# Attended product as 2x2 blocks in seven products, both energy triangles through DRAM, x and x2 transposed by DMA, the linear layer as a stage of its own

## The diff under test

The energy is still computed as its lower triangle, in units of up to four blocks, but each unit is stored to a DRAM scratch, and its blocks off the diagonal are transposed on TensorE and stored there too. The attended product takes two row tiles at a time from the scratch: the blocks of odd and even column tiles, with the two halves of the 1024 columns, form 2x2 block matrices, which are multiplied with seven products of half the depth in place of eight; sums of blocks are made ahead on GpSimd. The sums of the exponentials are made from a second, transposed load of the scratch. The attended rows go through another DRAM scratch (`x1_mem`), and the linear layer runs after the last attended tile. x and x2 are transposed by the DMA engines from their f16 halves. The loop over the batch entries is unrolled, and the transposed weights are kept in DRAM for the second entry.

```diff
+    e_mem = nc.dram_tensor("e_mem", (NB * NT, P, NT, P), F32).ap()
+    x1_mem = nc.dram_tensor("x1_mem", (NB * NT, P, D), F32).ap()
+    wf_mem = nc.dram_tensor("wf_mem", (NK, P, D), F32).ap()
+    w_mem = nc.dram_tensor("w_mem", (NB, P, 2, NK, D), F16).ap()
 # SyncE
+            def turn_x(b, t):
...
+                for s, half_done in ((0, xh_done), (1, xl_done)):
+                    sp.wait_ge(half_done, g + 1)
+                    sp.dma_start_transpose(xt(b, t)[:, 0, s, :, :], halves(t, s)).then_inc(xt_dma[t % 4], DMA)
+            def store_unit(b, u):
...
+                sp.dma_start(e_mem[b * NT + 4 * c:b * NT + 4 * c + n, :, j, :].rearrange("i p n -> p i n"), ...)
+            def store_turned(b, u):
...
+                sp.dma_start(e_mem[b * NT + j, :, 4 * c:4 * c + n, :], tstage[v % 2]...)
+            def load_strips(b, p):
...
+                for i in range(2):
+                    sp.dma_start(strip(pp, i), e_mem[b * NT + 2 * p + i].rearrange("p j n -> p (j n)")).then_inc(strip_dma[pp % 2], DMA)
+            def load_nat(g):
...
+                sp.dma_start(nat, e_mem[b * NT:(b + 1) * NT, :, t, :].rearrange("j p n -> p j n")).then_inc(nat_dma, DMA)
+            def turn_x2(g):
...
+                    sp.dma_start_transpose(f_turned(b, t)[:, s, :, :], f_split(b, t)[:, s, :]).then_inc(x2t_dma[g % 3], DMA)
 # TensorE
-                for k in range(NK):
-                    tr = nc.tensor.transpose(ps_xt[t][:, k * P:(k + 1) * P], xs[t % 2][:, k * P:(k + 1) * P], ident[:, :])
-                for k in range(NK):
-                    tr = nc.tensor.transpose(ps_c[:, k * P:(k + 1) * P], att[:, k * P:(k + 1) * P], ident[:, :])
-                    for q in range(h * HT, (h + 1) * HT):
-                        j = NT - 1 - q if q < HT else q - HT
-                        for c in range(2):
-                            mm = product(ps_b[:, c * BANK:(c + 1) * BANK], [pt[:, u, q, :] for u in range(2)],
-                                         [z[:, j, c * BANK:(c + 1) * BANK] for z in (x_high, x_low)], q == 0, q == NT - 1)
+            def turn_unit(b, u):
...
+                for i in range(beside(u)):
+                    tr = nc.tensor.transpose(bank(3)[:, i * P:(i + 1) * P], estage[ub % 3][:, i * P:(i + 1) * P], ident[:, :])
+            def attend(pp, k):
...
+                pe.wait_ge(h_done, n + 1)
+                pe.wait_ge(l_done, n + 1)
...
+                for q in range(NP):                      # NP = 8
+                    mm = product(ps, [ring(n)[:, s, q * P:(q + 1) * P] for s in range(2)], [right(k, q, s) for s in range(2)],
+                                 q == 0, q == NP - 1)
+            for b in range(NB):
+                for kind, n in order[b]:
...
+                for p in range(NP):
+                    for k in range(7):
+                        attend(b * NP + p, k)
...
+                for i in range(NT):
+                    feed_forward(b * NT + i)
 # VectorE, attended stage; evacuate(pp, k) adds one PSUM bank into f32 rows, 8 additions for a pair
+                for p in range(NP):
+                    for k in range(7):
+                        if k == 0 and p:
+                            evacuate(pp - 1, 6)
+                        if k >= 2:
+                            evacuate(pp, k - 1)
+                        if p < NP - 1 or k < 4:
+                            low(7 * pp + k + 3)
+                        if k == 0:
+                            if p:
+                                residual(g - 1)
+                                attended(g - 2)
...
+                        if k == 1 and p:
+                            residual(g - 2)
+                        if k == 2 and p + 1 < NP:
+                            less_minimum(pp + 1)
...
+                        if k == 6:
...
+                            attended(g + 1)
 # GpSimd, sums of blocks of one pair
+            def sums_first(pp):
...
+                nc.gpsimd.tensor_tensor(s1(pp), a_block(pp, 1, 0), a_block(pp, 1, 1), ALU.add).then_inc(sum_done, 1)
+                nc.gpsimd.tensor_tensor(a_block(pp, 1, 0), a_block(pp, 0, 0), a_block(pp, 1, 0), ALU.subtract).then_inc(sum_done, 1)
+            def sum_second(pp):
+                nc.gpsimd.tensor_tensor(a_block(pp, 0, 0), s1(pp), a_block(pp, 0, 0), ALU.subtract).then_inc(sum_done, 1)
+            def sum_fourth(pp):
...
+                nc.gpsimd.tensor_tensor(a_block(pp, 0, 1), a_block(pp, 0, 1), a_block(pp, 0, 0), ALU.subtract).then_inc(sum_done, 1)
```

More of the change, by code:

```diff
@@ L35 @@
 LN14 = 9.704060527839234
-XS = 1024.0
+XS = 256.0
+XF = 1024.0
 WS = 64.0
@@ L78, in sem @@
             return ctx.enter_context(nc.semaphore(name))
[L83 to L93, removed]
@@ L96, in sandwich @@
[L96 to L105, removed]
@@ L106, in sandwich @@
[L106 to L117, removed]
+        vmem = sb("vmem", [P, NP, 14 * KB16], F16)
@@ L159, in sandwich @@
[L159 to L196, removed]
+        banks = ctx.enter_context(nc.psum_tensor("banks", [P, 8 * BANK], F32))
@@ L200, in sandwich, with bank, pv_bank, left_factor @@
+        def bank(n, count=1):
+            return banks[:, n * BANK:(n + count) * BANK]
+        def pv_bank(n):
+            return bank(5 + n % (7 * NP) % 3)
+        def left_factor(n):
+            pp, k = n // 7, n % 7
+            return s1(pp) if k == 5 else a_block(pp, k in (3, 4), k in (2, 4, 6))
+        def f_bank(g, c):
+            return 4 + 2 * (g % 2) + c
         x_dma = [sem(f"x_dma{n}") for n in range(4)]
+        xt_dma = [sem(f"xt_dma{n}") for n in range(4)]
         x_stats = sem("x_stats")
-        x_norm = sem("x_norm")
+        x_small = sem("x_small")
@@ L247, in sandwich @@
+        pv_ps = sem("pv_ps")
+        evac_act = sem("evac_act")
+        evac_dve = sem("evac_dve")
+        nat_dma = sem("nat_dma")
+        esum_done = sem("esum_done")
+        rinv_done = sem("rinv_done")
+        coef_done = sem("coef_done")
+        raw_dma = [sem(f"raw_dma{n}") for n in range(4)]
+        att_done = sem("att_done")
+        a_stats = sem("a_stats")
+        a_small = sem("a_small")
         x1_done = sem("x1_done")
         x1_stats = sem("x1_stats")
-        x1_norm = sem("x1_norm")
+        x1_small = sem("x1_small")
@@ L274, in sandwich, with place, uses, stored @@
         const_step = sem("const_step")
[L275 to L288, removed]
-        XN, AN, RN, YN = range(4)
[L292 to L298, removed]
+        XN, AN, RN, YN = range(4)
+        def place(g):
+            return g ^ 1
+        def uses(g, n):
+            return g // n + 1
+        def stored(which, n, count):
+            return [(which[s], DMA * ((count - s + n - 1) // n)) for s in range(n) if count > s]
         block_of = ctx.enter_context(nc.Block())
@@ L315, in _, with store_out, step_t @@
+            def store_out(g):
+                sp.wait_ge(out_ready, g + 1)
+                sp.dma_start(out_tiles[g], f_y(g % NT)).then_inc(out_dma[g % 3], DMA)
+            def step_t(b, t):
+                if t < NT:
+                    turn_x(b, t)
+                if 2 <= t and t + 2 < NT:
+                    load_x(b, t + 2)
+            for t in range(4):
+                load_x(0, t)
             sp.dma_start(starts_i[:, :], starts.rearrange("(a n) -> a n", a=1).to_broadcast([KR, NSTART])).then_inc(const_dma, DMA)
@@ L373, in _ @@
+            for which, count in stored(out_dma, 3, NB * NT):
+                sp.wait_ge(which, count)
         @block_of.tensor
@@ new lines, in energy_unit @@
+            def energy_unit(b, u):
+                (j, c), n, ub = units[u], min(4, units[u][0] + 1 - 4 * units[u][1]), b * NU + u
+                pe.wait_ge(xt_dma[j % 4], 2 * DMA * uses(b * NT + j, 4))
+                if ub >= 3:
+                    pe.wait_ge(e_kept, ub - 2)
+                lhs, rhs = xt(b, j), xt(b, 4 * c, 4)
+                for k in range(NK):
+                    mm = product(bank(ub % 3)[:, 0:n * P], [lhs[:, 0, s, k, :] for s in range(2)],
+                                 [rhs[:, 0:n, s, k, :] for s in range(2)], k == 0, k == NK - 1)
+                mm.then_inc(e_ps, 1)
@@ new lines, in turn_unit, with turn_b @@
+            def turn_unit(b, u):
+                if u < 0 or not beside(u):
+                    return
+                ub, v = b * NU + u, b * NV + turned_until(u) - 1
+                pe.wait_ge(e_kept, ub + 1)
+                if v:
+                    pe.wait_ge(et_kept, v)
+                for i in range(beside(u)):
+                    tr = nc.tensor.transpose(bank(3)[:, i * P:(i + 1) * P], estage[ub % 3][:, i * P:(i + 1) * P], ident[:, :])
+                tr.then_inc(et_ps, 1)
+            def turn_b(b):
+                pe.wait_ge(b_dma, NA * DMA)
+                if b:
+                    pe.wait_ge(y_evac, 2 * NT)
+                for t in range(NK):
+                    tr = nc.tensor.transpose(bank(4, 2)[0:KR, t * P:(t + 1) * P], b_raw[:, t, :], ident[:, :])
+                tr.then_inc(bt_ps, 1)
```

(117 more changed lines are left out.)

1541 lines of the change are left out of this document (771 added, 770 removed).

## The program it belongs to

```python
x = L0_attn_x                                     # (2, 2048, 1024) f32
# attention without projections; _layernorm has no weights
h = _layernorm(x)
energy = einsum('bit,bjt->bij', h, h)             # 2048 x 2048 for each batch entry
attention = softmax(max(energy, -1) - energy)     # = softmax(-energy)
x = x + _layernorm(gamma * einsum('bij,bjt->bit', attention, h) + h)
# linear layer with a low-rank adapter chosen by batch entry
y = einsum('bsd,od->bso', _layernorm(x), weight) + bias + lora(b)   # weight 1024 x 1024, rank 16
x = x + _layernorm(y)
```

## The kernel as it stood

| what | value |
|---|---|
| median of three runs | 1557.69 us |
| profiled execution, span | 1555.3 us |
| PE busy | 1511.1 us (97%) |
| DVE busy | 709.6 us (46%) |
| ACT busy | 456.3 us (29%) |
| POOL busy | 340.8 us (22%) |
| chain that ended last, by engine | PE 90%, DVE 5%, issue 2% |
| DMA | 61.15 MB, mean 39 GB/s |

### Profiler output for the unedited kernel

One profiled execution on the slowest core, in us unless ns is written; L12 is line 12 of the kernel. 1 busy time (PEld: TensorE's weight loads), 2 busy tenths in 40 slices (PEclk: granted clock), 3 DMA queues, 4 the chain that ended last, 5 costly groups with the idle time before them and its releaser, 6 DMA issues.

```text
span 1555.3 us, 19562 instructions
## 1 busy us (share of the span) xinstructions
PE 1511.1 (97%) x7716; PEld 764.0 (49%) x7716; DVE 709.6 (46%) x1212; ACT 456.3 (29%) x492; POOL 340.8 (22%) x486
## 2 busy tenths in 40 slices
PE   6999989999999999999999999999999999999996
PEld 4554544444444545444555554444445545445543
DVE  5422276655544443333553223765545444433323
ACT  5312023333323323222443111232332322223321
POOL 4322001221221221222442110012222212221221
PEclk9999999999999999999999999999999999999999
DMA  4110022010000010001131000310000110000010
GB/s 127 57 39 15 0 71 70 0 55 28 28 28 27 28 55 28 28 28 54 55 111 55 28 1 1 100 41 28 28 28 27 36 47 27 28 27 28 28 55 28
DMA packets 19825, 61.15 MB, mean 39 GB/s; under 512 B 5168, under 2 KB 5168, under 8 KB 19728
## 3 DMA queue, kind: packets, MB, share of 16 engines
q1 hardware_dynamic: 19728, 59.84, 11.4%
HBM read 43.06 MB, written 16.78 MB: 38 GB/s over the span
## 4 chain that ended last, share of the span: by engine, by line
PE 90%; DVE 5%; issue 2%; ACT 1%; POOL 1%; DMA 1%; DVEq 0%; POOLq 0%; ACTq 0%; SPq 0%
PE ps_b L380 41%; PE ps_a L380 21%; PE ps_c L380 21%; PE ps_a L489 2%; PE ps_c L535 2%; PE ps_c L445 1%; DVE bn L593 1%; PE ps_b L390 1%; DVE region L772 1%; PE ps_c L390 1%; DMA energy<-in_L_attn_x 1%; DVE col_min L690 1%; PE ps_a L498 1%; DVE energy L753 0%; DVE region L742 0%
## 5 line engine op out<-in xcount | busy, mean ns | idle before, releaser
L380 PE MATMUL ps_b<-x_high,region 128*128 128x512 f16 x2048 | 634.7, 380 | 2.5 <-DVE region L794 2.5
L380 PE MATMUL ps_b<-x_low,region 128*128 128x512 f16 x1024 | 388.9, 380 | 0.0
L380 PE MATMUL ps_c<-region 128*128 128x512 f16 (+1 forms) x1632 | 366.3, 381 | 7.4 <-DVE region L764 5.0
L380 PE MATMUL ps_a<-region 128*128 128x512 f16 (+3 forms) x1920 | 359.8, 348 | 1.5 <-DVE region L609 1.5
L380 PEld LDWEIGHTS ps_b<-x_high,region 128*128 128x128 f16 x2048 | 201.6, 98 | 245.3 <-issue 17.3
L380 PEld LDWEIGHTS ps_a<-region 128*128 128x128 f16 x1920 | 181.4, 99 | 171.3 <-DVE region L609 1.8
L1094 POOL TENSOR_SCALAR veps<-mv 128x1 f32<-128x1 f32 x128 | 24.4, 190 | 1065.5 <-DVE mv L599 1061.6
L380 PEld LDWEIGHTS ps_c<-region 128*128 128x128 f16 (+1 forms) x1632 | 157.3, 98 | 194.4 <-issue 6.2
L593 DVE BATCH_NORM_STATS2 bn<-region 128x6 f32<-128x512 f32 x192 | 123.7, 685 | 71.1 <-POOL region L1138 68.8
L380 PEld LDWEIGHTS ps_b<-x_low,region 128*128 128x128 f16 x1024 | 100.3, 98 | 107.6 <-issue 0.3
L617 DVE TENSOR_SCALAR_CACHE_REDUCE energy<-ps_a 128x512 f32<-128x512 f32 (+2 forms) x80 | 48.8, 609 | 192.3 <-PE ps_a L380 192.3
(11 more groups left out here) (104 smaller groups left out, 1132.1 us busy)
## 6 DMA issues: line engine op xcount, KB each, us to landing
energy<-in_L_attn_x SPq DMA_DIRECT2D x32, 512.0 KB, 3.3
region<-in_L_attn_x SPq DMA_DIRECT2D x32, 512.0 KB, 4.2
out_x<-region SPq DMA_DIRECT2D x32, 512.0 KB, 2.9
region<-in_L_ffn_weight SPq DMA_DIRECT2D x16, 512.0 KB, 3.5
bias_b<-in_L_ffn_bias SPq DMA_DIRECT2D x1, 512.0 KB, 6.5
region<-in_L_ffn_lora_A SPq DMA_DIRECT2D x2, 192.0 KB, 3.1
b_raw<-in_L_ffn_lora_B SPq DMA_DIRECT2D x3, 64.0 KB, 3.8
starts_i<-L_ffn_lora_start_indices SPq DMA_DIRECT2D x1, 0.8 KB, 6.4
```

The source lines that it names most:

```text
L380: mm = nc.tensor.matmul(ps, left[u], right[v], start=first and n == 0, stop=last and n == 2)
```

## Measured

Slower: a run takes 7.3% more time than it did.

The kernel after takes 1669.42 us (median of four runs, 1668.45 to 1671.51), beside 1556.55 us for the kernel before on the same chip. The ratio is 1.0728, with a 95% interval of 1.0706 to 1.0751: it is slower by 7%, about 113 us.

The account below looks back on a forecast made before the run. TensorE, busy 97% of the span, was taken as the bound: 1557.7 less 155 us gives a floor of about 1403 us; waiting of 20 us (pairs), 20 us (start) and 12 us (stage changes) made 1455 us, range 1400 to 1580.

Parts of the forecast that it names:

- The saved work on TensorE: Whole kernel: seven products for eight 83 us, 608 fewer transposes 66 us, row sums about 6 us; 155 us, all on the path.
- The pace of the rows: TensorE: matmuls of 512 columns follow each other every 0.216 us, 48 in 10.36 us.
- the price of waiting in the energy stages: Waiting outside the attended pairs: 20 us for a longer start and 12 us for the changes of stage.
- the longer start: Kernel start: first tiles pass split, DMA transpose and block sums with little energy work beside them; 20 us.
- the changes of stage: Passing from one stage to the next: another 12 us of waiting.
- The attended stage: Per pair TensorE 36.2 us, VectorE some 28 us, GpSimd about 15 us; fits but tightly chained, 20 us lost in all.
- The risk that was named: DMA transposes, shown by no row: at 8 us each, the 32 linear-layer tiles add 180 us, to about 1630 us; slower overall 0.18.
- That the traffic fits: DMA queues: traffic rises to about 200 MB, 140 GB/s, and on average fits; 128 GB/s used a share of 0.37.

## Review

### Why the prediction was wrong

The prediction was 1455 us, in a range of 1400 to 1580 us, and faster with 0.80. The kernel took 1669.4 us and is slower.

**The main cause.** The slowdown comes from the preparation of x and the weights, in the two energy stages and, for the first x tiles of entry two, beside the linear layer of entry one. It does not come from the seven products, the DMA transposes or the stores to the scratch. The two energy stages took 331 and 282 us where they had taken 211 and 199 us. They now hold the block sums of x, the split of the weights, and a ring of four x buffers in which a buffer is free only behind the last sum. Every engine goes through this in a fixed order. With three things changed at once (the statistics of x one step later in the order of VectorE, so that it no longer stands in front of a load just issued, no block sums of x, no weight work in entry two) the kernel took 1506.2 us, and the second energy stage was back at 203.2 us, with every store and every DMA transpose still in it. That kernel leaves out work that the result needs; it shows the cause, and is no remedy. Taken one after the other they gave 60 us (1669.4 to 1609.4), 54 us (to 1555.1) and 49 us (to 1506.2). The first two hide one another: leaving the block sums out gave only 19 us (1650.2) as long as VectorE still stood waiting for the load of x, and its wait for that load grew from 126.5 to 150.6 us. The weight work of entry two was worth about the same with the sums (46 us) and without them (49 us).

**The saved work on TensorE: right in size.** The prediction took off 83 us for seven products in place of eight, 66 us for 608 transposes and 6 us for row sums, 155 us in all. The pace of the rows held: 48 matmuls of 512 columns still took 10.52 us. PE busy fell by 105.5 us, less than 155. The clock works against it: the mean granted clock was 0.916, and in the energy stages 0.85 and 0.86 where it had been 1.00. Of the two levels, 1.2 and 2.4 GHz, the lower one was granted behind TensorE's waits. In the second energy stage PE was busy for 220.8 us; with the three links out and some 200 small matmuls fewer (about 10 us) it was 193.4 us, so about 17 us of that stage's busy time, by this estimate, is the slow clock. How the rest of the missing 50 us divides was not measured. The Trainium skill, "TensorE: Matmul & The Clock Gate", section "What's actually happening", says that the clock follows how busy the engine has been. By that rule the wait and the slow matmuls behind it are one cost; the trace agrees, since with all three links out the second energy stage was granted 0.98. Where an attended product and a linear layer stand alone, at the end of the kernel, the gain is there: 511.0 us for 581.3 us.

**The step that failed: the price of waiting in the energy stages.** The prediction put the longer start at 20 us and the changes of stage at 12 us, and treated all saved work as lying on the path. It looked at the energy stage only as a start, a few tiles long. But in the two stages the time in which TensorE stood idle grew from 15 to 100 us and from 4 to 61 us, 142 us in all where 32 were allowed for, and the slower clock came on top. x tiles arrive all through a stage, in the first one about every 15 us (VectorE's low halves of successive tiles stand at 60, 78, 90, 106 and 120 us), where the kernel before had one each 6 to 11 us in the same tiles (43, 49, 58, 68 and 79 us). A row of the energy takes TensorE only 1.3 us more than the row before it (24 matmuls of 128 columns, an estimate from 0.216 us for 512), so TensorE starves in the first half of each stage. The weight work that the diff moves into this stage was counted nowhere, and the block sums of x only at the start. The weights had been prepared inside an attended product before, where TensorE was still busy for 15.1 of 18 us (212 to 230 us). One entry's weights now cost 41 us of its energy stage (260.8 to 219.4 us with them left out), of which only about 10 us are matmuls, by estimate.

**The attended stage: mis-sized.** The prediction gave a pair 36.2 us of TensorE, 28 us of VectorE and 15 us of GpSimd, and 20 us of loss in all. VectorE's sum was right (232.9 us for eight pairs, 29.1 us each), GpSimd's was low (163.4 us, 20.4 us each). But from pair to pair it took 42.54 us, and the two stages of eight pairs took 332 us each where the matmuls alone need 290: about 85 us were lost where 20 had been put. So this term holds some 65 us of the 214 us by which the forecast was too low. The rest lies in the energy stages and the linear layer of entry one. Busy time below TensorE's is no proof that a stage fits. Exponentials, block sums, low halves, additions and residuals of one pair pass through three engines, each of which takes its instructions in order. That they close a loop was argued from the orders, and is in part shown: with a third buffer of attended rows and the subtraction for the next pair earlier in the orders of VectorE and GpSimd, a pair took 40.75 us and the kernel 1647.7 us. What sets the rest is open. In that kernel VectorE's busy time for the same work grew from 232.9 to 274.7 us, mostly because its residuals now ran into GpSimd's subtraction (3.11 us each for 1.29), so part of what the new order gave was lost again.

**The risk that was named did not come.** The strongest way to the other side was a DMA transpose of 8 us. They landed in 3.2 us, four of them in 3.8 us (medians). DMA traffic was 250 MB where 200 MB had been estimated, and 150 GB/s where 140 had been; cutting the energy stores to one partition of 128 saved 9 us (1660.4). That the traffic fits held.

**What stays open.** The first energy stage was still 283.8 us, against 211 us, with the later statistics and without block sums. It still has its weight work, including the transposes of the weights, and TensorE's first work stands at 14.9 us, behind the first DMA transpose, where it stood at 9.1 us before (a transpose of x). The weight work of this entry was not taken out, so its share was not measured. Starting with four x tiles instead of six ahead of the first energy row did nothing (1607.2 against 1609.4 us).

### What to carry to other kernels

When work is taken off an engine that is 97% busy, ask of each stage what will then end last in it, and look above all at work that the change moves out of a stage where it ran beside busy matmuls: here the attended product and the linear layer of entry two gained 70 us, and moved weight work, block sums and an order of instructions turned that into a loss of 113 us in the whole. Follow one step of a ring of buffers through the orders of all engines, and do not put an instruction that waits for a fresh load in front of one that frees a bank; moving one such instruction was worth 60 us. Links of one loop hide each other, so an experiment that takes out one of them and gains little (19 us) does not clear it; take out two. And busy times below that of the busiest engine do not prove that a stage fits: here 36.2, 29.1 and 20.4 us on three engines made a pair of 42.5 us.

### Unexpected in the hardware

VectorE and GpSimd hold each other up for whole instructions. The timelines of the two engines in the kernel after, one stretch of the attended stage:

```profile
1235.59 0.16 DVE L852 RECIPROCAL rinv<-esum 128x1 f32<-128x1 f32 x1
1235.78 2.34 DVE L854 SCALAR_TENSOR_TENSOR coef<-rinv,x_q,gamma_b 128x1 f32<-128x1 f32 x1
1238.15 1.29 DVE L859 SCALAR_TENSOR_TENSOR xmem<-xmem,coef,smem 128x1024 f32<-128x1024 f32 x1
```

```profile
1235.75 2.35 POOL L1246 TENSOR_TENSOR xmem<-xmem 128x1024 f32<-128x1024 f32 x1 [5.42 <-DVE xmem L823]
```

VectorE's operation on one column took 2.34 us and ended 0.02 us behind GpSimd's addition of 1024 columns, which had started 0.03 us ahead of it. This came back in 14 of the 32 times. The same operation ten microseconds later, beside no such addition, took 0.22 us. The low half of the block sums (L747), made while GpSimd makes its own, has a median of 2.40 us, where its shortest took 1.23 us.

The kernel with the new order in the attended stage shows the same in both directions:

```profile
463.75 2.28 DVE L818 TENSOR_TENSOR xmem<-xmem,mb 128x2048 f32<-128x2048 f32 x1
463.95 2.48 POOL L1178 TENSOR_TENSOR a_r<-veps,neg_half 128x1 f32<-128x1 f32 x1
466.76 4.55 POOL L1224 TENSOR_TENSOR xmem<-xmem,mb 128x2048 f32<-128x2048 f32 x1
466.83 5.55 DVE L869 SCALAR_TENSOR_TENSOR smem<-xmem,a_r,smem 128x1024 f32<-128x1024 f32 x1 [0.80 <-POOL a_nb L1180]
```

GpSimd's operation on one column, 0.55 us elsewhere, took 2.48 us behind VectorE's subtraction. Then VectorE's residual, 1.28 us elsewhere, took 5.55 us: it ended 1.07 us behind GpSimd's subtraction, about its own length. Two such instructions that start together thus cost their sum, and the later one is booked as busy while it waits.

The Trainium skill, "SBUF — State Buffer", section "SBUF: two separate sides", calls the port pair that these two engines share an exclusive lock, held for the whole instruction, which a VectorE operation with two SBUF inputs also takes, against a GpSimd operation that reads SBUF; the traces agree, with 2.34 us for 0.22. So the busy times of the two engines cannot be laid beside each other as if they ran apart: in the attended stage of the kernel after they are 232.9 and 163.4 us, together 396 us in a stage of 332 us, and each holds time in which the engine only waited for the other.
